# A vision tower's second expert layer: eight blocks in place through all experts, and a dense pair behind each chunk of 8, 8 and 8 blocks

### What does this kernel compute?

```python
def _L1_ffn_ref(x, router_weight, router_bias, w_gate, w_up, w_down):
    ...
    combine = _route(xf, router_weight, router_bias)   # T x 16, four non-zero per token
    # out = sum over e of combine[:, e] * (silu(x @ w_gate[e].T) * (x @ w_up[e].T)) @ w_down[e].T
```

### What does the change do?

The dense range grows from four blocks (20 to 23) to eight (16 to 23), and the second chunk shrinks from 12 blocks to 8. The order now has one dense pair ahead of the chunks, as before, and one behind each of the three chunks. The store order of results is adapted: when a dense pair follows a unit, all results up to that unit are stored at once.

```diff
-CHUNKS = ((0, 8), (8, 20), (24, 32))
-DENSE = (20, 24)
+CHUNKS = ((0, 8), (8, 16), (24, 32))
+DENSE = (16, 24)
...
                 self.order += [("sorted", c, j)]
                 if late and j >= OWN_FROM:
                     self.order += late[j - OWN_FROM:j - OWN_FROM + 1]
-        self.order += [("dense", d, 0) for d in range(1, len(self.dense))]
+            self.order += [("dense", c + 1, 0)]
...
-                while x >= 0 and done <= (x - 2 if x + 1 < len(flow.of_move) else x):
+                while x >= 0 and done <= (x if flow.order[flow.of_move[x] + 1][0] == "dense" else x - 2):
                     store(done)
```

### What did one profiled run look like?

The page is one execution under the profiler, slowest core; times in us unless marked ns, Lnnn a source line. Parts: engine busy times, 40 slices in busy tenths (PEclk is TensorE's granted clock), DMA queues, the critical chain, the costliest instruction groups (busy, mean ns, idle before and its releaser), DMA issues. The chain is left out here.

```text
span 1613.0 us, 37348 instructions
## 1 busy us (share of the span) xinstructions
PE 1389.4 (86%) x14188; PEld 1219.6 (76%) x14188; DVE 1048.1 (65%) x2196; ACT 759.6 (47%) x1288; POOL 662.0 (41%) x888
## 2 busy tenths in 40 slices
PE   6979999999999986878891798889966999989983
PEld 5867778888888876778891576667656988989982
DVE  4754465575575485766665577888758767566754
ACT  5424444444444442335551476677632355656630
POOL 4015312102102004456545254334365676674775
PEclk9989999999999998889995798999975999999997
DMA  7304655244345005236752010000044367877843
GB/s 282 118 28 165 224 181 172 78 138 156 98 135 184 2 2 209 79 113 221 230 177 88 6 31 21 2 2 2 2 190 169 106 226 252 270 241 242 273 139 92
DMA packets 142885, 215.59 MB, mean 134 GB/s; under 512 B 14336, under 2 KB 112768, under 8 KB 141824
## 3 DMA queue, kind: packets, MB, share of 16 engines
q1 hardware_dynamic: 121648, 160.20, 29.8%
q0 software_dynamic: 18624, 52.45, 10.2%
q10 hardware_dynamic: 2448, 0.61, 0.2%
HBM read 103.64 MB, written 109.58 MB: 132 GB/s over the span
## 5 line engine op out<-in xcount | busy, mean ns | idle before, releaser
L125 PE MATMUL e_p_gu<-e_w_hi,e_xt_hi 128*128 (+1 forms) x676 | 202.2, 299 | 11.0 <-DVE e_xt_lo L723 9.1
L125 PE MATMUL e_p_gu<-e_w_lo,e_xt_hi 128*128 (+1 forms) x676 | 195.9, 290 | 0.0
L125 PE MATMUL e_p_gu<-e_w_hi,e_xt_lo 128*128 (+1 forms) x676 | 195.9, 290 | 0.0
L125 PEld LDWEIGHTS e_p_gu<-e_w_hi,e_xt_hi 128*128 128x128 f32 x676 | 134.3, 199 | 13.4 <-issue 11.8
L1274 POOL DMA_INDIRECT e_xn<-results,e_row_of x112 | 114.9, 1026 | 63.7 <-issue 26.1
L125 PEld LDWEIGHTS e_p_gu<-e_w_lo,e_xt_hi 128*128 128x128 f32 x676 | 134.7, 199 | 0.0
L125 PEld LDWEIGHTS e_p_gu<-e_w_hi,e_xt_lo 128*128 128x128 f32 x676 | 134.4, 199 | 0.0
L125 PE MATMUL e_p_y<-e_w_hi,e_hid_hi 128*128 (+1 forms) x338 | 112.2, 332 | 7.3 <-DVE e_hid_lo L742 7.0
L1255 POOL DMA_INDIRECT rows<-e_xn,e_row_of x96 | 95.9, 999 | 45.2 <-issue 22.0
L1940 DVE TENSOR_TENSOR a_ot_lo<-a_O,a_ot_hi 128x1024 fp32r<-128x1024 f32 x32 | 39.1, 1223 | 114.9 <-ACT a_ot_hi L1883 114.9
L125 PE MATMUL a_J<-a_xt_hi,w_qk_hi 128*128 128x512 f32 x256 | 107.0, 418 | 7.4 <-DVE a_xt_lo L1958 5.4
(11 more groups left out here) (335 smaller groups left out, 4393.0 us busy)
## 6 DMA issues: line engine op xcount, KB each, us to landing
e_moved<-rows SPq DMA_DIRECT2D x121, 256.0 KB, 3.5
results<-e_y SPq DMA_DIRECT2D x121, 256.0 KB, 3.2
rows<-a_zero SPq DMA_DIRECT2D x28, 1024.0 KB, 5.8
pa_x<-in_x SPq DMA_DIRECT2D x7, 1536.0 KB, 6.4
w_qk_in<-in_we SPq DMA_DIRECT2D x24, 384.0 KB, 6.3
we_parts<-w_qk_in SPq DMA_DIRECT2D x24, 384.0 KB, 2.3
we_parts<-a_e_lo SPq DMA_DIRECT2D x24, 384.0 KB, 2.5
e_w_hi<-we_parts SPq DMA_DIRECT2D x4, 1536.0 KB, 16.1
```

The source lines that it names most:

```text
L125: mm = eng.matmul(out, lhs[a], rhs[b], start=start and n == 0, stop=stop and n == len(terms) - 1, skip_group_check=skip)
```

### How fast was the old version?

| what | before |
|---|---|
| time, median of 3 | 1616.87 us (1616.1 to 1620.95) |
| the profiled execution | 1614.77 us, span 1613.0 us |
| TensorE matmul busy | 1389.4 us, 86% |
| VectorE busy | 1048.1 us, 65% |
| ScalarE busy | 759.6 us, 47% |
| GpSimd busy | 662.0 us, 41% |
| mean granted TensorE clock | 0.925 |

### What was predicted before the run?

TensorE was taken to set the pace until the last sorted result, then GpSimd's gathers the end: 1588 + 3.5 + 60 = 1652 us span, about 1655 us time, stated as 1653 us, 8 in 10 between 1643 and 1662; slower 0.96.

### Did it help?

Run time went up by 3.4%.

The changed kernel takes 1672.3 us (median of 9 runs, 1666.8 to 1679.0) against 1616.5 us (10 runs) of the kernel before, a ratio of 1.034 [1.032, 1.037]: 3.4% slower, and above the forecast range. The profiled execution took 1666.2 us, with a span of 1664.4 us, 51.4 us over the span before. That execution is among the fastest of its kernel, 6.1 us under the median (1.7 us before), so 4.4 of the 55.8 us stand in no trace.

What follows compares the result with a forecast made beforehand.

Steps and rivals of the forecast that it cites:

- Pace of the units (2.37 and 2.80 us) and the sum of 53.4 us: Second expert layer, before the last sorted result: 8 sorted units fewer (-22.4 us), two dense pairs more (+75.8 us), +53.4 us TensorE work.
- The end is the same 60 us away, with the last dense pair in its shadow: After chunk 2's gathers begin: the end follows 60 us later, as before (1552.9 to 1613), hiding the last dense pair.
- The dense pairs can hide perhaps 8 us of idle time, combines may put 4 back: Sorted part: of TensorE's 14.5 us idle, dense pairs hide perhaps 8; chunk 1's combines in shorter units return some 4.
- 16 scatters fewer: GpSimd in the second expert layer: 16 scatters and 16 gathers fewer, set against the added TensorE work.
- at 1539 us: Forecast's reading of the last sorted result in the kernel before; expected about 49 us later, near 1588 us.
- GpSimd's lag: Chunk 2's gathers began 13 us after the last result; would begin some 3.5 us after it, giving back about 10 us.
- forecast at 1591.5: Start of chunk 2's gathers: last sorted result near 1588 us plus some 3.5 us.
- its own sum of 1655: Whole kernel: 1588 + 3.5 + 60 = 1652 us span, about 1655 us time, lowered to 1653 for more hidden idle time.
- The way to "not slower", idle time and lag swallowing the work: Rival for the second expert layer: TensorE's idle time and GpSimd's lag swallow the 53 us; faster 0.02, same 0.02.
- the forecast's own bound: Limit on that rival: all 14.5 us idle and 10 us lag recovered still leave +29 us, 1646 us.

### Why was the prediction wrong in size and right in direction?

The main cause of the measured 55.8 us is TensorE work set ahead of the last sorted result. Two dense pairs more and eight sorted units fewer are 32 x 2.37 - 8 x 2.80 = 53.4 us at pace, and that result came 56.0 us later in the span (1545.8 to 1601.8). In the profiled executions this closes: 53.4 us of work and 6.2 us more of waits, less 3.6 us because the stretch began earlier, put the result 56.0 us later; the gathers followed it 3.5 us more closely and their tail was 1.1 us shorter, which leaves the 51.4 us of span. Taking 28 of those dense units out, by running the two middle pairs through 2 instead of 16 experts, brought the kernel from 1672.3 to 1599.6 us. With VectorE's combines moved out of the way in both kernels the change still costs about 36 us; the other 20 us are waits behind combines, which were hidden before. Of the forecast's steps:

**Pace of the units (2.37 and 2.80 us) and the sum of 53.4 us: right.** With VectorE's combines moved to later units and nothing else changed, the two dense pairs and chunks 1 and 2 ran within 4.0 us of that pace.

**"The end is the same 60 us away, with the last dense pair in its shadow": right.** The step said that GpSimd's gathers of the last chunk set the end. The tail from the first of them was 60.1 us before and 59.0 after. It also is why the placement costs: with the three later dense pairs all at the end the gathers hide behind 48 units, and the same work took 1646.9 us, 25 us less. GpSimd issues an indirect DMA of 128 rows every 1.3 us there, and 32 of them with the small fills in between take 50 us. The Trainium skill, in "DMA: Bandwidth & Descriptors", section "Issuing engine by pattern", assigns indirect transfers to GpSimd. The trace agrees in that all 96 gathers stand on that engine, one after the other.

**"The dense pairs can hide perhaps 8 us of idle time, combines may put 4 back": wrong, and the step of the mechanism that failed.** TensorE's idle time up to the last sorted result rose from 18.2 to 23.9 us, and the units' time over pace from 31.8 to 38.0 us, where the forecast had it fall by 4: this term was 10 us off. The step named the right mechanism, a combine that comes ahead of its gathers, but for chunk 1 alone, whose combines cost 4.2 us of waits in their dense pair. Chunk 0's combines it left out, and they cost 8.9 us in one wait and 3.9 us in smaller ones. It counted 16 scatters fewer as a gain, but chunk 0's gathers began only 6 us earlier, because GpSimd waited 23.5 us for the row numbers of chunk 2. The combines are placed by a count of units, and 16 dense units pass in 38 us where 16 sorted ones took 45. VectorE stood 9.4 us in the first combine, and TensorE 8.9 us behind it. Moving the combines alone took the changed kernel to 1649.0 us, about 23 us less. The same kind of edit on the kernel before gave 4.6 us (1612.5 us), not clear of noise, because there GpSimd's 80 gathers in a row set the end anyway. So the change costs about 36 us without combine waits (1649.0 - 1612.5) and 55.8 with them.

**The last sorted result of the kernel before "at 1539 us": misread.** That row was the last result but one; the last is at 1545.8, behind a combine wait of TensorE of 3.8 us. It put the forecast 7 us too early. It also made GpSimd's lag look like 13 us, of which 10 would be given back; the lag was 7.1 us (1545.8 to 1552.9), after the change 3.6 us, so 3.5 us came back. These are the same 7 us, seen from the other side. A lag as the forecast had it does appear once the combine waits are gone: with the combines moved in both kernels it was 13.8 us before the change and 3.6 after it, and 10.2 us came back.

In the span the terms close: the first gather of chunk 2 was forecast at 1591.5 and came at 1605.4, 13.9 us later. Of that 7.2 us are the misread row and 10.2 us the waits, less 3.6 us for the earlier start. The tail was 1 us shorter, which makes 1664.4 against the forecast 1652. The forecast then said 1653 us for the time: it took 2 us off its own sum of 1655 for more idle time hidden, which did not happen, and the median lies about 4 us further above the profiled execution than before, which no trace explains.

**The way to "not slower", idle time and lag swallowing the work: did not happen.** By the forecast's own bound, all idle time and lag together left +29 us; measured, the idle time grew. Only with both the pairs at the end and later combines did the larger dense range come near the kernel before, at 1628.2 us, still 0.6% slower. The two are near enough separate terms: the placement is worth 25 us with the early combines and 21 us with the later ones, the combines 23 us with the pairs between the chunks and 19 us with them at the end.

### What carries over to other kernels?

Work that needs no transfer can hide a serial tail of transfers only if it stands behind the work that the tail waits for: the same dense pairs cost 25 us more ahead of it. Where an in-order engine takes a side task at a fixed count of steps, recount when the steps change length; a shift of some units in VectorE's combines was worth 23 us in the changed kernel, in which TensorE set the pace, and only 4.6 us in the kernel before, in which GpSimd's gathers did. Before moving one task of an in-order queue forward, ask who waits for the one it passes: gathers ahead of scatters removed an 8.9 us wait and made one of 22 us.

### What did the runs show that was not expected?

A wait of TensorE costs more than its length. After the 8.9 us in the changed kernel the granted clock was 0.56 in the next 6 us, near the lower of its two levels (1.2 of 2.4 GHz), and 1.00 again after that; the unit behind the wait took 4.7 us instead of 2.8. With combines moved it was 1.00 in each of the four parts from the end of chunk 0 to the last sorted result. The Trainium skill, "TensorE: Matmul & The Clock Gate", section "What's actually happening", describes a clock gate with just two rates, 1.2 and 2.4 GHz, that falls back when the array is idle. The trace agrees: the granted clock fell to 0.72 on average in the 9 us of the wait, having been 1.00 in the 13 us before it.

All executions of the changed kernel, the profiled one among them, spread over 13 us, and the longer ones have the lower mean clock: 1665.6 us at 0.933, 1679.0 us at 0.922, 1678.4 us at 0.919. Which stretch loses its clock in those runs was not traced.
